# Gate projections of a selective scan in its last groups, and ScalarE's share of the feed-forward tiles beside the scan

## The edit

- The eight gate projections of a batch move from `mback` into groups 54 and 57 to 63 of its scan. ScalarE copies each from PSUM to a tile of its own (`m_z`, in the space of the other batch's normalized input), three groups later or at the scan's end.
- `mback` begins with all eight silus on ScalarE in one go; VectorE multiplies, ScalarE makes the high part, VectorE the low part, TensorE only the output projection.
- For the ffn tiles beside the scan, ScalarE applies the bias and silu in one instruction (it was bias, then tanh) and makes the high part three groups after VectorE's product; VectorE does one product and the low part (it was two products, the high part and the low part).
- The last two ffn pieces move from groups 52 and 53 to 55 and 56, and the ffn's sums are added to x within the scan, in group 57 (it was behind the scan).
- The raw gate units are now loaded and split by GpSimd ahead of these groups. The layer norm in `mback` sits one tile later.

```diff
@@ -66,6 +66,8 @@
 FF_GROUPS, FF_FIRST, FF_AHEAD = 6, 2, 2
+Z_AT = (54, 57, 58, 59, 60, 61, 62, 63)
+Z_BANK = (4, 4, 0, 1, 2, 3, 4, 0)
 G_KEEP = G_REP + 2
@@ -117,11 +119,11 @@
     s += [("fgate", 1, 1, 5), ("fproj", 1, 1, 5), ("mssm", 0), ("fmul", 1, 1, 5), ("fdown", 1, 0), ("mturn", 0)] + scan(0)
-    s += back(0)[:2] + [("ln_rows", 1)] + back(0)[2:3] + [("ln_turn", 1, 4)] + back(0)[3:]
+    s += back(0)[:3] + [("ln_rows", 1)] + back(0)[3:DT] + [("ln_turn", 1, 4)] + back(0)[DT:]
     s += front(1)[:2] + [("ln_rows", 0)] + front(1)[2:5] + [("ln_turn", 0)] + front(1)[5:DT]
     s += [("fgate", 0, 0, 5), ("fproj", 0, 0, 5), ("mssm", 1), ("fmul", 0, 0, 5), ("fgate", 0, 1, 5), ("fproj", 0, 1, 5), ("mturn", 1)]
     s += [("fmul", 0, 1, 5)] + scan(1)
-    s += back(1)[:2] + [("ln_rows", 0)] + back(1)[2:3] + [("ln_turn", 0, 4)] + back(1)[3:]
+    s += back(1)[:3] + [("ln_rows", 0)] + back(1)[3:DT] + [("ln_turn", 0, 4)] + back(1)[DT:]
     s += [("ln_rows", 1), ("gqa_v", 0, 0), ("ln_turn", 1)] + flat(ffn(1)) + [("ln_rows", 1), ("gqa_v", 0, 1), ("ln_turn", 1)]
@@ -135,7 +137,7 @@
     if k >= FK:
-        return ("down", k - 1, r) if k == FK and r < 2 else None
+        return ("down", k - 1, r - 3) if k == FK and r in (3, 4) else None
     return [("gate", k, 0), ("gate", k, 1), ("down", k - 1, 0), ("up", k, 0), ("up", k, 1), ("down", k - 1, 1)][r]
@@ -144,6 +146,11 @@
     return first + [piece for piece in map(ff_beside, places) if piece]
+
+
+def z_pieces(local):
+
+    return [Z_AT.index(local)] if local in Z_AT else []
 
@@ -182,12 +189,12 @@
         pieces = ff_pieces(item[1], item[2] * PER_PAIR + item[3])
-        return [(dict(gate="fg", up="fu", down="fd")[kind], k) for kind, k, part in pieces if part == 0]
+        gates = [("mg", i) for i in z_pieces(item[2] * PER_PAIR + item[3])]
+        return [(dict(gate="fg", up="fu", down="fd")[kind], k) for kind, k, part in pieces if part == 0] + gates
     if kind == "mproj":
         return [("mx", item[2])]
     if kind == "mback":
-        i = item[2]
-        return ([("mg", i)] if i < DT else []) + ([("mo", i - 1)] if i else [])
+        return [("mo", item[2] - 1)] if item[2] else []
     if kind == "gqa_v":
@@ -280,7 +287,7 @@
 
-    direct = [it[0] == "scan" for it in items for _ in item_units(it)]
+    direct = [it[0] == "scan" and name[0] != "mg" for it in items for name in item_units(it)]
     wanted = sorted({order[u] for u in range(len(order)) if direct[u]})
@@ -386,6 +393,9 @@
 
+        z_parts = [nc.alloc_sbuf_tensor_at(f"m_z_{n}", [P, B * HC * L], F32, offset=base, align_bytes=4) for n, base in enumerate(hT_at)]
+        m_z = [[part[:, ((1 - b) * HC + k) * L:((1 - b) * HC + k + 1) * L] for part in z_parts for k in range(HC)] for b in range(B)]
+
         g_v = cut("g", TT * 1024, TT)
@@ -497,6 +507,14 @@
 
+            def passed(name):
+
+                uses[name] = uses.get(name, 0) + 1
+
+            def latest(name, sem):
+
+                eng.wait_ge(sem, uses[name])
+
             def f_reuse():
@@ -642,8 +660,8 @@
                     load_units(nxt)
-                elif it[0] == "fadd":
-                    sp.wait_ge(s["m_dt_sub"], DT * (2 - b))
+                elif it[0] == "scan" and it[2] * PER_PAIR + it[3] == Z_AT[0]:
+                    sp.wait_ge(s["m_dt_sub"], DT * (b + 1))
                     load_units(nxt)
@@ -1047,6 +1065,8 @@
                     ff_piece(1 - b, *piece)
+                for i in z_pieces(local):
+                    project(claim(Z_BANK[i], s["m_bank_read"]), ("mg", i), b, s["f_gate"])
                 states_turned(1)
@@ -1062,9 +1082,8 @@
                 if i < DT:
-                    project(claim(4 + i % 2, s["f_gated"]), ("mg", i), b, s["f_gate"])
-
-                    drains[s["f_mul"].name] += 1
+                    for sem in (s["f_gated"], s["f_mul"]):
+                        drains[sem.name] += 1
                 if i:
@@ -1303,8 +1322,20 @@
                 c["f_done"]()
-                go(A(f_s[:, :], f_g[:, :], ACT.Tanh, scale=0.5), s["f_tanh"])
+                go(A(f_s[:, :], f_g[:, :], ACT.Tanh, scale=0.5), s["f_second"])
                 c["skip_f"]()
+
+            def ff_gate(k):
+
+                need(s["f_gate"])
+                reuse("f_g", s["f_mul"])
+                go(A(f_g[:, :], ps[:, 4], ACT.Silu, bias=col("b_gate", k, k + 1)), s["f_gated"])
+
+            def ff_high(k):
+
+                c["latest"]("f_g", s["f_mul"])
+                c["f_reuse"]()
+                go(A(f_hi[:, k % 2], f_s[:, :], ACT.Copy), s["f_second"])
 
@@ -1409,6 +1440,11 @@
                         go(A(m_l[:, r], m_e[:, r], ACT.Ln, bias=1.0), s["m_dt_ln"])
+
+                def gates_kept(i):
+
+                    need(s["f_gate"])
+                    go(A(m_z[b][i], ps[:, Z_BANK[i]], ACT.Copy), s["m_bank_read"])
 
@@ -1456,19 +1492,35 @@
                 if place == 4 and k + FF_FIRST < FK:
-                    ff_silu(k + FF_FIRST)
+                    ff_gate(k + FF_FIRST)
+                if place == 2 and 0 < k <= FK - FF_FIRST:
+                    ff_high(k - 1 + FF_FIRST)
+                for i in z_pieces(local - 3):
+                    gates_kept(i)
                 if g == 6 and later:
                     time_steps_2()
                 if local == GROUPS - 1:
                     for k in (n - 1, n):
                         for t in range(TT):
                             states_kept(k, t)
+                    for i in range(DT - 3, DT):
+                        gates_kept(i)
 
             def mback(b, i):
-                if i < DT:
-                    need(s["f_gate"])
-                    reuse("f_g", s["f_mul"])
-                    did(A(f_g[:, :], ps[:, 4 + i % 2], ACT.Silu), s["f_gated"])
+                def high(k):
+                    c["passed"]("f_g")
+                    c["latest"]("f_g", s["f_mul"])
+                    c["f_reuse"]()
+                    go(A(f_hi[:, k % 2], m_z[b][k], ACT.Copy), s["f_second"])
+
+                if i == 0:
+                    own(s["m_bank_read"], 0)
+                    for k in range(DT):
+                        go(A(m_z[b][k], m_z[b][k], ACT.Silu), s["f_gated"])
+                        if k in (1, 2):
+                            high(k - 1)
+                elif 2 <= i < DT:
+                    high(i)
 
@@ -1613,7 +1665,7 @@
             for n, it in enumerate(items):
-                if it[0] == "fproj" or it[0] == "mback" and it[2] < DT:
+                if it[0] == "fproj":
 
@@ -1772,13 +1824,23 @@
                 need(s["f_gated"])
-                need(s["f_tanh"])
+                need(s["f_second"])
                 did(V.scalar_tensor_tensor(f_g[:, :], f_s[:, :], 1.0, f_g[:, :], ALU.add, ALU.mult))
                 need(s["f_up"])
                 did(V.scalar_tensor_tensor(f_s[:, :], ps[:, bank], col("b_up", k, k + 1), f_g[:, :], ALU.add, ALU.mult), s["f_mul"])
                 c["f_reuse"]()
                 did(V.tensor_scalar(f_hi[:, k % 2], f_s[:, :], 0.5, None, ALU.mult))
                 did(V.scalar_tensor_tensor(f_lo[:, k % 2], f_s[:, :], 0.5, f_hi[:, k % 2].bitcast(F32), ALU.mult, ALU.subtract), s["f_split"])
+
+            def fmul_whole(k):
+                need(s["f_gated"])
+                need(s["f_up"])
+                go(V.scalar_tensor_tensor(f_s[:, :], ps[:, 4], col("b_up", k, k + 1), f_g[:, :], ALU.add, ALU.mult), s["f_mul"])
+
+            def flow(k):
+                need(s["f_second"])
+                c["f_reuse"]()
+                go(V.tensor_tensor(f_lo[:, k % 2], f_s[:, :], f_hi[:, k % 2].bitcast(F32), ALU.subtract), s["f_split"])
 
@@ -1871,21 +1933,26 @@
                 if place == FF_GROUPS - 1 and k + FF_FIRST < FK:
-                    fmul_tanh(k + FF_FIRST)
+                    fmul_whole(k + FF_FIRST)
+                if place == 1 and 0 < k <= FK - FF_FIRST:
+                    flow(k - 1 + FF_FIRST)
+                if local == Z_AT[1]:
+                    add_accumulators(1 - b, s["f_acc"])
                 if g == PER_PAIR - 1:
                     held.append(b * (DT // 2) + j)
                     if j + 1 == DT // 2:
                         skip()
 
-            def fadd(b):
-                add_accumulators(b, s["f_acc"])
-
             def mback(b, i):
+                for k in range(i and i + 1, min(i + 2, DT)):
+                    need(s["f_gated"])
+                    go(V.tensor_tensor(m_z[b][k], m_xs[:, k], m_z[b][k], ALU.mult), s["f_mul"])
                 if i < DT:
-                    need(s["f_gated"])
-                    did(V.tensor_tensor(f_s[:, :], m_xs[:, i], f_g[:, :], ALU.mult), s["f_mul"])
+                    need(s["f_second"])
                     c["f_reuse"]()
-                    split(f_hi[:, i % 2], f_lo[:, i % 2], f_s[:, :], s["f_split"])
+                    go(V.tensor_tensor(f_lo[:, i % 2], m_z[b][i], f_hi[:, i % 2].bitcast(F32), ALU.subtract), s["f_split"])
+                    if i == DT - 1:
```

(15 more changed lines are left out.)

## What the kernel has to compute

```python
x = x + attention(layernorm(x))
x = x + ffn(layernorm(x))
x = x + mamba(layernorm(x))
x = x + ffn(layernorm(x))
...                                # three more residual layers

def ffn(h):
    gate = silu(h @ w_gate.T + b_gate)
    up = h @ w_up.T + b_up
    return (gate * up) @ w_down.T + b_down

def mamba(h):
    proj = h @ W_in.T
    x, gate = proj[..., :1024], proj[..., 1024:]
    x = silu(conv(x))
    dt, B, C = ...
    for t in range(L):             # per channel, 16 states
        state = state * exp(dt[t] * A) + dt[t] * x[t] * B[t]
        y[t] = sum(state * C[t])
    y = (y + x * D) * silu(gate)
    return y @ W_out.T
```

## Where the time went without the edit

| | |
|---|---|
| median of 3 runs | 2699.69 us |
| the profiled execution | 2675.79 us, its span 2674.0 us |
| granted TensorE clock, mean | 0.957 of full speed |
| PE busy | 2307.4 us (86%) |
| DVE busy | 1966.1 us (74%) |
| ACT busy | 1487.1 us (56%) |
| POOL busy | 952.8 us (36%) |
| the chain that ended last | PE 57%, DVE 24%, issue 9%, ACT 6% |
| first and last start of a scan instruction (two batches) | 540.5 and 1241.7 us |

### Profiler output for the unedited kernel

One profiled execution on the slowest core, in us unless ns is written; L12 is line 12 of the kernel. 1 busy time (PEld: TensorE's weight loads), 2 busy tenths in 40 slices (PEclk: granted clock), 3 DMA queues, 4 the chain that ended last, 5 costly groups with the idle time before them and its releaser, 6 DMA issues.

```text
span 2674.0 us, 35779 instructions
## 1 busy us (share of the span) xinstructions
PE 2307.4 (86%) x12152; PEld 1749.1 (65%) x12152; DVE 1966.1 (74%) x3049; ACT 1487.1 (56%) x3000; POOL 952.8 (36%) x872
## 2 busy tenths in 40 slices
PE   5999989878778878777996999998899999988677
PEld 4345367656656656665775788876688887866556
DVE  4845843699998679999536778874778785299996
ACT  1652730478764377766112666662566665488941
POOL 3031156200043300023665476754556755521110
PEclk8996999989999989999998999999899999999889
DMA  6342257131111132110331011112111211210000
GB/s 221 74 136 72 65 169 229 63 123 56 56 44 40 52 142 63 57 44 28 83 107 51 25 60 48 56 48 60 36 48 44 60 43 59 76 38 17 13 1 32
DMA packets 95515, 182.93 MB, mean 68 GB/s; under 512 B 10376, under 2 KB 11016, under 8 KB 94184
## 3 DMA queue, kind: packets, MB, share of 16 engines
q1 hardware_dynamic: 95336, 180.65, 22.4%
HBM read 150.27 MB, written 29.95 MB: 67 GB/s over the span
## 4 chain that ended last, share of the span: by engine, by line
PE 57%; DVE 24%; issue 9%; ACT 6%; DMA 2%; POOL 1%; SPq 1%; DVEq 0%; ACTq 0%; POOLq 0%
PE ps L747 48%; PE ps L761 6%; DVE m L1841 3%; PE ps L908 2%; DVE m L1867 2%; DVE f_lo L1634 2%; DVE k_low L2057 1%; DMA stack_scratch<-a 1%; DVE tables L2057 1%; ACT tables L1420 1%; PE ps L1027 1%; DVE k_rows L2064 1%; DVE f_hi L1633 1%; DVE hT_lo L1662 1%; DVE k_rows L2067 1%
## 5 line engine op out<-in xcount | busy, mean ns | idle before, releaser
L685 POOL TENSOR_SCALAR w_hi<-w_in 128x512 fp32r<-128x512 f32 x351 | 252.0, 718 | 1202.3 <-DMA w_in<-units 615.5
L686 POOL TENSOR_TENSOR w_lo<-w_in,w_hi 128x512 fp32r<-128x512 f32 x351 | 481.7, 1372 | 29.3
L747 PE MATMUL ps<-hT_hi,w_lo 128*128 128x512 f32 x864 | 363.1, 420 | 27.5 <-DVE loose L1761 8.2
L747 PE MATMUL ps<-hT_hi,w_hi 128*128 128x512 f32 x864 | 345.8, 400 | 0.0
L747 PE MATMUL ps<-hT_lo,w_hi 128*128 128x512 f32 x864 | 345.1, 399 | 0.0
L1867 DVE TENSOR_TENSOR_SCAN m<-m,m 128x1026 f32<-128x1026 f32 x128 | 303.2, 2369 | 6.2 <-ACT m L1435 0.3
L1420 ACT ACTIVATE tables<-ps,m 128x256 f32<-128x256 f32 x512 | 214.0, 469 | 139.3 <-PE ps L761 128.4
L761 PE MATMUL ps<-tables,m 128*128 128x128 f32 x1024 | 168.0, 288 | 136.3 <-DVE m L1867 64.4
L761 PEld LDWEIGHTS ps<-tables,m 128*128 128x128 f32 x1024 | 119.4, 145 | 198.7 <-ACT tables L1420 123.4
L747 PEld LDWEIGHTS ps<-hT_hi,w_lo 128*128 128x128 f32 x864 | 167.9, 194 | 70.2 <-issue 14.0
L747 PE MATMUL ps<-g,g 128*128 128x128 f32 (+3 forms) x704 | 173.2, 394 | 37.2 <-ACT g L1497 14.8
(11 more groups left out here) (266 smaller groups left out, 5244.7 us busy)
## 6 DMA issues: line engine op xcount, KB each, us to landing
w_in<-units SPq DMA_DIRECT2D x362, 256.0 KB, 2.7
w_hi<-halves_scratch SPq DMA_DIRECT2D x57, 256.0 KB, 2.7
w_lo<-halves_scratch SPq DMA_DIRECT2D x57, 256.0 KB, 3.2
stack_scratch<-a SPq DMA_DIRECT2D x48, 256.0 KB
a<-stack_scratch SPq DMA_DIRECT2D x64, 192.0 KB, 4.3
m<-bc_scratch SPq DMA_DIRECT2D x8, 1024.0 KB, 8.0
halves_scratch<-w_hi SPq DMA_DIRECT2D x29, 256.0 KB, 3.3
halves_scratch<-w_lo SPq DMA_DIRECT2D x29, 256.0 KB, 3.5
```

The source lines that it names most:

```text
L685: c["did"](nc.gpsimd.tensor_scalar(w_hi[:, r], w, 1.0, 1.0, ALU.mult, ALU.mult), s["unit_hi"])
L686: c["did"](nc.gpsimd.tensor_tensor(w_lo[:, r], w, w_hi[:, r].bitcast(F32), ALU.subtract), s["unit_split"])
L747: ins = T.matmul(out, lhsT, rhs, start=start, stop=stop)
```

## Measured

New time over old: 1.0094, so slower.

The kernel became slower: 2719.19 us, median of 6 runs (2717.01 to 2733.43), against 2699.02 us before; the ratio is 1.0094, 95% interval 1.0067 to 1.0120, which is 18 to 32 us. The profiled execution took 2727.46 us.

A forecast was written before the change was run, and what follows sets the result against it. The prediction took VectorE to set the pace in the scan and TensorE behind it. It summed 12 us from the output stage and 4 us from the ffn tiles to 16 us less, 2684 us, range 2660 to 2704.

The forecast's parts named there:

- 4 us won in the ffn tiles beside the scans: Scan: of 20 us of VectorE work removed, only some 4 us were expected to arrive, because of waits for ScalarE.
- 12 us behind them: Output stage: moving the gate projections into the last groups was to save about 6 us a batch, 12 in all.
- on average it fits: Scan, ScalarE: two table loads a tile, 2.57 us, 46 us in all, fit since it is busy 46.26 of 60 us.
- The wait before the low part: Ffn tiles beside the scan: VectorE's low part waits about 1 us a tile for ScalarE's high part.
- the 20 us of work taken off it: Ffn tiles beside the scan: VectorE loses one product and the high part, 1.1 us a tile, 9 tiles a scan.
- the cost of the last groups: Scan's tail: a projection makes a group about 5.1 us instead of 3.43; seven of them cost 12 us.
- the late start: Output stage: the first output matmul waits for last outputs, VectorE's products and both split parts, some 4 us of idle TensorE.
- 22.9 us leave the output stage: Behind the scan: eight projections at 2.86 us each leave TensorE's output stage, per batch.
- a silu between exps costs a load each way: Scan, ScalarE: silu isn't in exp's table, so silu and each return to exp reload it, 1.28 us per load.
- GpSimd beside the scan slows VectorE: Scan's tail, within the slower case: GpSimd's splitting slows VectorE, so that the output stage's gain is used up.
- The slower side that the forecast named: Scan: VectorE waits 2 us at each of 18 low parts, output gain used up: 2716 us; slower by over 0.5%: 0.15.

## Looking back

### Why the prediction was wrong

The forecast was 2684 us, 16 us less, with 2660 to 2704 as its range; the kernel took 2719 us, a ratio of 1.0094 (1.0067 to 1.0120), 18 to 32 us more. The forecast was a sum: 4 us won in the ffn tiles beside the scans and 12 us behind them. The traces have 33.6 us lost in the scans' first 54 groups and 2.5 us won from there to the last output.

**The main cause is the table loads beside the scan.** The scan needs exp in every group, and each of the 18 silus between them was preceded by a table load of its own, and in 16 cases another followed before the next exp (the other two ran into a load that was there before). So the changed kernel makes 34 more table loads of 1.283 us beside the scans, 44 us of ScalarE. With tanh in place of silu and nothing else changed (another function, but an instruction as long, 686 ns for 687), the kernel came to a ratio of 0.9992 (0.9968 to 1.0015), and the first 54 groups of the two scans together fell from 537.5 to 503.2 us. One ffn tile in the changed kernel (start us, us, engine, line, operation, xcount, [idle before <- what ended it]):

```profile
1087.26 1.28 ACT L1332 ACT_TABLE_LOAD   x1
1088.55 0.69 ACT L1332 ACTIVATE loose<-ps,tables 128x512 f32<-128x512 f32 x1
...
1089.38 0.47 PE L765 MATMUL ps<-hT_hi,w_lo 128*128 128x512 f32 x1 [1.61 <-ACT loose L1332]
...
1089.99 1.28 ACT L1471 ACT_TABLE_LOAD   x1
...
1091.28 0.72 ACT L1471 ACTIVATE m<-m_rows,negA 128x512 f32<-128x512 f32 x1
...
1091.91 0.82 ACT L1456 ACTIVATE tables<-ps,m 128x256 f32<-128x256 f32 x2
...
1092.79 0.66 PE L779 MATMUL ps<-tables,m 128*128 128x128 f32 x4 [0.91 <-ACT tables L1456]
```

The silu (L1332) waits 1.28 us for its table, and the decay behind it (L1471, exp) again. Both loads reach TensorE. Its next ffn projection writes into the PSUM bank that the silu reads, and stood 1.61 us for it; the copy of the states (L1456) behind the decay is late by both, and TensorE stood 0.91 us for it before it could turn the next states. In each of three pairs of kernels that differ in the loads alone, these two waits of TensorE together were 28 to 30 us longer with the loads, over both scans (88.5 against 59.7 us in the changed kernel and its twin with tanh).

**The step that failed: "on average it fits".** The forecast set the loads against ScalarE's idle time, busy 46 of 60 us, and charged nothing for them. But before the change ScalarE's idle time was waiting. In the 253 us around groups 0 to 54 of the second scan it was idle for 66 us, and 56.1 of them went to this wait of the kernel before (us in total, times, longest us):

```profile
ACT tables L1420 <- PE ps L761: 56.1, 57, 3.1
```

It waited there for TensorE to turn states, in a loop of turn, copy, turn back and ffn piece that feeds VectorE. A delay in this loop passes on wherever the others have no lead. In three pairs of kernels with and without the loads, 27.2, 31.4 and 34.3 us of the 44 us arrived, 62% to 79%, where the forecast had nothing. That VectorE is nearly always busy doesn't show how far ahead of it ScalarE is. (36 loads were forecast, 34 made.)

**The wait before the low part: right in kind, too small in size.** The forecast expected VectorE to wait about 1 us a tile, 18 us in all, for ScalarE's high part. It waited 35.9 us, and 26.2 us without any load, more than the 20 us of work taken off it. (18 us of waits would have left 2 of the 20 us and not the 4 in the sum, a slip without weight.) The longest one in the changed kernel:

```profile
1106.25 0.63 PE L765 MATMUL ps<-hT_hi,w_lo 128*128 128x512 f32 x1
...
1108.62 0.84 ACT L1456 ACTIVATE tables<-ps,m 128x256 f32<-128x256 f32 x2 [2.82 <-PE ps L779]
1109.35 0.72 ACT L1471 ACTIVATE m<-m_rows,negA 128x512 f32<-128x512 f32 x1
...
1109.97 0.62 ACT L1338 ACTIVATE f_hi<-loose 128x512 fp32r<-128x512 f32 x1
...
1110.63 0.69 DVE L1843 TENSOR_TENSOR f_lo<-loose,f_hi 128x512 fp32r<-128x512 f32 x1 [6.45 <-ACT f_hi L1338]
```

The low part (f_lo L1843) waits 6.45 us. The high part (L1338) comes behind a decay and a state copy, and that copy waited 2.82 us for TensorE, whose states stand behind a piece of the ffn at the half clock (0.63 us a matmul where others here take 0.39 us). With the copy one group earlier this wait vanished, and groups 0 to 54 of both scans took 14.3 us less without the loads and 17.2 us less with them; with the earlier copy and no loads the kernel was faster than before, at 0.9938 (0.9918 to 0.9958). With the copy earlier but the loads kept it stayed slower, at 1.0033 (1.0009 to 1.0057).

On the table sets the Trainium skill, "ScalarE: Activation LUTs", section "Table sets: the hidden batching unit", puts tanh in exp's set and advises to batch calls by set. The traces agree for this pair: the old tanh stood between the scan's exps without a single load. The same page's section "What ACT_TABLE_LOAD costs" gives about 1283 ns for the load and about 1380 ns more for a drain, 2.66 us in all. The traces show the 1283 ns but not the drain: behind the 34 new loads the next activation starts 1.29 to 1.30 us after the load's start, so 1.29 us is the price here.

**The gate projections: the cost of the last groups and the late start were both foreseen, and too small.** Forecast: 22.9 us leave the output stage, 12 come back in the last groups, 4 in front of the first output matmul, so 6 us a batch stay (22.9 - 12 - 4 is 6.9; this slip and the one above cancel in the sum). Measured from group 54 to the last output added to x: 1.2 and 1.3 us a batch. With this move alone (the ffn tiles as before) the kernel stood at 1.0005 (0.9980 to 1.0029). Two of the changed kernel's last groups (timeline):

```profile
1287.12 0.60 PE L779 MATMUL ps<-tables,m 128*128 128x128 f32 x4
...
1287.84 3.25 DVE L1929 TENSOR_TENSOR_SCAN m<-m,m 128x1026 f32<-128x1026 f32 x1
...
1291.01 1.57 DVE L1903 TENSOR_TENSOR m<-m,m 128x1024 f32<-128x1024 f32 x1
...
1291.60 2.12 POOL L704 TENSOR_TENSOR w_lo<-w_in,w_hi 128x512 fp32r<-128x512 f32 x1
...
1292.34 0.60 PE L779 MATMUL ps<-tables,m 128*128 128x128 f32 x4
1292.62 3.25 DVE L1929 TENSOR_TENSOR_SCAN m<-m,m 128x1026 f32<-128x1026 f32 x1
```

TensorE needs 5.2 us a group (1287.12 to 1292.34), which is the forecast's 5.1. VectorE needs 4.8: its scan takes 3.25 us where it takes 2.29 without GpSimd's work beside it, its inputs 1.57 where they take 1.20, as GpSimd now splits a gate unit in most of these groups. The turn-back of the last states ends 54.1 us after the start of group 54's scan, where it ended 39.3 us after it: 14.7 us come back, not 12. (This holds all eight projections and the two ffn pieces that moved here; the forecast counted seven projections.) Then the start of the output projections:

```profile
1308.46 1.53 PE L1045 MATMUL ps<-tables 128*128 128x128 f32 x8
...
1310.98 1.28 ACT L1519 ACT_TABLE_LOAD   x1
...
1315.08 0.80 PE L765 MATMUL ps<-w_hi,f_lo 128*128 128x512 f32 x1 [5.08 <-DVE f_lo L1953]
...
1315.67 0.63 PE L765 MATMUL ps<-w_lo,f_hi 128*128 128x512 f32 x1
```

TensorE idles 5.08 us. Before the change it waited 1.18 us at that place, so 3.9 us are new, as much as the forecast put down. The last states, the products with x on VectorE, the table load for silu, silu, product, high part, low part all stand ahead of the first output matmul, where the first projection used to run beside them. What the forecast lacked is that after this idle time TensorE starts at the half clock, 0.43 us from matmul to matmul until 1320.4 us, where 0.23 us is its pace at full clock; the window of these 6 us has a granted clock of 0.51. Twelve matmuls at 0.20 us more are 2.4 us. So 22.9 - 14.7 - 3.9 - 2.4 = 1.9 us, of the size of the 1.2 and 1.3 measured.

**What held:** work taken off VectorE shortens the scan where nothing else holds it up (with no loads and the early copy, 15 of the 20 us arrived: 244 to 245 us where 242 was the bound); a silu between exps costs a load each way; GpSimd beside the scan slows VectorE. The slower side that the forecast named (2716 us, a chance of 0.15 for slower by over 0.5%) has ScalarE behind after each pair of loads and VectorE waiting 36 us before the low parts. The time and the 36 us came out, in part by luck: 26 of the 36 us come from the place of the high part, behind its group's copies and decays, and not from the loads, and most of what the loads cost passes through TensorE.

**Still open:** how much of the loads' loss passes through TensorE's clock. In 60 us of the second scan (the same place) it was 1.00 before and 0.91 after, but over all of groups 0 to 54 only 0.96 and 0.94. For the same matmuls in these groups of both scans TensorE was busy 5 to 11 us longer with the loads than without, in the three pairs, against 27 to 34 us lost. Estimated from this, the clock is the smaller part; no run held it apart from the waits.

### What to carry to other kernels

An engine's idle share is no room for new work if that time is a wait inside the loop that feeds the pace-setting engine: ask which result comes later when this engine is late, and price an insertion there at most of its length (62% to 79% here) until a trace shows a lead. Before an activation goes between others, look whether it shares their table: the longer way in the same table (bias, tanh, one more product; ratio 1.0005) was no dearer here than one instruction with two loads (1.0032, the high part on VectorE in both). When half of an operation moves to another engine, place it a whole step ahead of its reader in that engine's order; here one group earlier turned 26 us of such waits into none in the kernel without loads, and the two scans took 14 us less.

### What the runs showed of the hardware

- A scan instruction of VectorE (128x1026, 2.29 us) takes 2.57 to 3.35 us, mostly 3.25 to 3.27, when GpSimd's subtraction of two tiles runs beside it, and the product of inputs (128x1024) mostly 1.57 us in place of 1.20; GpSimd's own instructions stretch from 0.62 and 1.29 us to as much as 2.48 and 2.14 in these groups. Beside GpSimd's rounded copy of one tile alone the scan instruction kept its 2.29 us (1.81 us side by side at 1259.37 us). The Trainium skill, "GPSIMD Engine Reference", section "1. Specifications", says that the two share their SBUF interfaces and collide where VectorE reads two inputs from SBUF. Both of these do, and the traces agree that the two engines hold each other up; but the scan instruction was slowed only where GpSimd, too, read two tiles.
- TensorE came out of 5.08 us of idle time at the half clock (1.2 GHz) and stayed there for 12 matmuls of the output projections. In the kernel before, with a wait of 1.18 us at that place, the first output matmuls ran 0.23 us apart at the full clock (2.4 GHz).
- Executions of untouched code differ: 16.6 us in the first 540 us of two traces, with the granted clock of the first 100 us at 0.91 and 0.80. The spans of the two traces differ by 51.5 us, the medians of the timed runs by 20.
